# Rows of GpSimd joined by VectorE in the first shell of the first batch, and one row of logits per step issued behind the fill

**Trace summary.** The page is one execution under the profiler, slowest core; times in us unless marked ns, Lnnn a source line. Parts: engine busy times, 40 slices in busy tenths (PEclk is TensorE's granted clock), DMA queues, the critical chain, the costliest instruction groups (busy, mean ns, idle before and its releaser), DMA issues.

```text
span 509.5 us, 11468 instructions
## 1 busy us (share of the span) xinstructions
PE 494.6 (97%) x3274; PEld 312.1 (61%) x3274; DVE 349.5 (69%) x922; ACT 272.8 (54%) x889; POOL 214.8 (42%) x189
## 2 busy tenths in 40 slices
PE   8989999999999999999999999999999999999992
PEld 7557574766657555575747556665747666575530
DVE  5758675677847775677847776677756778477526
ACT  6888453664626544564727555464536646265510
POOL 2334214184533824275332934357241845338200
PEclk9999999999999999999999999999999999999997
DMA  7899959999699979999699997999699996997031
GB/s 239 279 357 350 375 182 285 332 348 366 186 342 335 372 255 273 340 346 368 190 322 340 373 329 211 334 337 377 198 306 356 357 365 172 340 338 249 15 69 41
DMA packets 145088, 147.14 MB, mean 289 GB/s; under 512 B 54960, under 2 KB 104112, under 8 KB 145072
## 3 DMA queue, kind: packets, MB, share of 16 engines
q1 hardware_dynamic: 145072, 146.95, 89.4%
HBM read 142.74 MB, written 4.19 MB: 288 GB/s over the span
## 4 chain that ended last, share of the span: by engine, by line
PE 96%; ACT 2%; DVE 1%; issue 0%; POOL 0%; POOLq 0%
PE Y L747 45%; PE FB L699 25%; PE MB L724 20%; PE Y L664 1%; PE MB L734 1%; PE Y L666 1%; PE Y L640 1%; ACT A L415 1%; ACT K L428 1%; PE MB L650 0%; PE FB L650 0%; ACT L445 0%; PE FB L734 0%; ACT K L420 0%; PE Y L650 0%
## 5 line engine op out<-in xcount | busy, mean ns | idle before, releaser
L747 PE MATMUL Y<-K,Z 128*64 128x512 f32 x1024 | 231.9, 598 | 0.0
L428 ACT ACTIVATE K<-MB 128x512 f32<-128x512 f32 (+3 forms) x288 | 149.6, 525 | 93.2 <-PE MB L724 90.7
L341 POOL TENSOR_TENSOR K<-K,A 128x512 f32<-128x512 f32 x96 | 122.1, 1279 | 138.4 <-DVE K L528 137.8
L528 DVE TENSOR_TENSOR FB<-FB,K 128x512 f32<-128x512 f32 (+1 forms) x224 | 126.9, 580 | 60.4 <-PE FB L699 58.1
L747 PEld LDWEIGHTS Y<-K,Z 128*64 128x64 f32 x1024 | 68.5, 136 | 124.2 <-issue 124.2
L724 PE MATMUL MB<-ident,K 128*128 128x128 f32 x960 | 140.6, 273 | 1.1 <-ACT K L428 1.0
L535 DVE CUSTOM_DVE_ANT_0 K<-FB,A 128x512 f32<-128x512 f32 (+1 forms) x224 | 126.4, 575 | 7.7
L699 PE MATMUL FB<-ident,L 128*128 128x128 f32 x768 | 113.4, 275 | 0.3 <-DVE deg_parts L535 0.2
L724 PEld LDWEIGHTS MB<-ident,K 128*128 128x128 f32 x960 | 111.1, 140 | 3.0 <-issue 2.6
L699 PEld LDWEIGHTS FB<-ident,L 128*128 128x128 f32 x768 | 87.5, 140 | 27.2 <-issue 18.6
L528 DVE TENSOR_TENSOR K<-FB,K 128x512 f32<-128x512 f32 x96 | 66.0, 688 | 51.7 <-PE FB L699 51.6
(11 more groups left out here) (67 smaller groups left out, 207.9 us busy)
## 6 DMA issues: line engine op xcount, KB each, us to landing
K<-in_adj SPq DMA_DIRECT2D x80, 1024.0 KB, 9.1
L<-in_adj SPq DMA_DIRECT2D x96, 512.0 KB, 6.8
Z<-in_x SPq DMA_DIRECT2D x32, 128.0 KB, 7.0
HY<-in_x SPq DMA_DIRECT2D x8, 512.0 KB, 8.8
out<-HY SPq DMA_DIRECT2D x7, 512.0 KB, 4.9
out<-HY SPq DMA_DIRECT2D x2, 256.0 KB, 2.6
K<-in_L_gnn_U SPq DMA_DIRECT2D x1, 128.0 KB, 2.9
ws<-in_L_gnn_w_scale SPq DMA_DIRECT2D x1, 0.5 KB, 4.2
```

The lines of the kernel that those rows point to most:

```text
L341: pool.tensor_tensor(K[:, I, S, t, :], K[:, I, S, t, :], A[:, a_at[n]:a_at[n + 1]], ALU.mult).then_inc(pool_joined, 1)
L428: act.activation(K[:, S, I, t, 0:P * w], MB[:, j % NMB, 0:P * w], ACT.Copy, accum_out=deg_parts[:, W * S + t, part:part + 1]).then_inc(mir ...
L528: dve.tensor_tensor(goal, bank, own, ALU.add).then_inc(add_done, 1)
L747: last = pe.matmul(Y[C * h:C * (h + 1), k, :], Z[:, W * R + t, :], K[:, R, 2 * k + h, t, :], start=(R == 0 and t == 0), stop=(R == NS - 1 ...
```

**Timings so far.**

| what | value |
|---|---|
| time, median of 3 (lowest to highest) | 513.07 us (512.1 to 513.4) |
| profiled execution: time / span | 511.34 us / 509.5 us |
| TensorE busy | 494.6 us (97%) |
| VectorE, ScalarE, GpSimd busy | 349.5, 272.8, 214.8 us |
| granted TensorE clock, mean | 0.994 |
| DMA traffic | 147.14 MB, mean 289 GB/s |
| chain that ended last | PE 96%, ACT 2%, DVE 1% |

**Reference program.**

```python
# x: (8, 2048, 64), adj: (8, 2048, 2048), U: (2048, 16), all f32
Ws = 0.5 * (adj + swapaxes(adj, -1, -2))
A = sigmoid(U @ U.T)                       # the same for all 8 batches
K = Ws * A
deg = maximum(K.sum(-1), 1e-12); d = rsqrt(deg)
K = K * d[:, :, None] * d[:, None, :]
out = layernorm(x + w_scale * einsum('bnm,bmc->bnc', K, x))   # over the 64 channels
```

**Modification.** The rows of POOL_JOINS in the first row of squares are named LEAD (six rows, of fills 3, 5, 7, 9, 11 and 13). In the first batch alone VectorE joins and sums them as it does its own, signalling row_summed; GpSimd's product and ScalarE's sum of these rows are left out there. In the steps 1 to 16 of the first batch the last row of logits of the step is issued after the step's fill.

```diff
@@ -40,6 +40,8 @@
 
     POOL_JOINS = [n for n, (_, I, S, t, _, _) in enumerate(ROWS) if I < S and t % 2 == 0]
     DVE_JOINS = [n for n in range(NR) if n not in POOL_JOINS]
+
+    LEAD = [n for n in POOL_JOINS if ROWS[n][1] == 0]
     NPJ, NDJ = len(POOL_JOINS), len(DVE_JOINS)
 
     NFB, NMB, NL = 3, 3, 3
@@ -387,7 +389,7 @@
                         centre(b - 1)
                     if not last:
                         for n in POOL_JOINS:
-                            if ROWS[n][0] == f:
+                            if ROWS[n][0] == f and not (first and n in LEAD):
                                 join(b, n, first)
                 if not first and not last:
                     finish(b - 1)
@@ -416,7 +418,7 @@
 
             def sum_row(b, n):
                 _, I, S, t, _, _ = ROWS[n]
-                act.wait_ge(pool_joined, b * NPJ + up_to(POOL_JOINS, n) + 1)
+                act.wait_ge(pool_joined, b * NPJ + up_to(POOL_JOINS, n) + 1 - len(LEAD))
                 act.activation(K[:, I, S, t, :], K[:, I, S, t, :], ACT.Copy,
                                accum_out=deg_parts[:, W * I + t, S:S + 1]).then_inc(row_summed, 1)
 
@@ -478,7 +480,7 @@
                                 copy_turned(b, j)
                     if not last:
                         for n in POOL_JOINS:
-                            if ROWS[n][0] + ROW_SUM_LAG == s:
+                            if ROWS[n][0] + ROW_SUM_LAG == s and not (first and n in LEAD):
                                 sum_row(b, n)
                     if not first and not last and s == STD_AT:
                         deviation(b - 1)
@@ -517,14 +519,14 @@
                 dve.wait_ge(right_copied, c + 1)
                 dve.tensor_copy(UL[LOW, columns_of(c)], UT[LOW, 1, columns_of(c)]).then_inc(low_copied, 1)
 
-            def add(b, n):
+            def add(b, n, first):
                 f, I, S, t, w, at = ROWS[n]
                 bank = FB[:, f % NFB, at:at + P * w]
                 own = K[:, I, S, t, CH - P * w:CH]
                 if I < S and t == 0:
                     dve.wait_ge(w_loaded[I, S], (b + 1) * 16)
                 dve.wait_ge(fill_turned, b * NF + f + 1)
-                goal = own if n in POOL_JOINS else bank
+                goal = own if n in POOL_JOINS and not (first and n in LEAD) else bank
                 dve.tensor_tensor(goal, bank, own, ALU.add).then_inc(add_done, 1)
 
             def join(b, n, first):
@@ -535,7 +537,8 @@
                 dve.tensor_tensor_reduce(out=K[:, I, S, t, CH - P * w:CH], in0=FB[:, f % NFB, at:at + P * w],
                                          in1=A[:, a_at[n]:a_at[n + 1]], scale=1.0, scalar=0.0,
                                          op0=ALU.mult, op1=ALU.add,
-                                         accum_out=deg_parts[:, W * I + t, S:S + 1]).then_inc(dve_joined, 1)
+                                         accum_out=deg_parts[:, W * I + t, S:S + 1]).then_inc(
+                    row_summed if n in POOL_JOINS else dve_joined, 1)
 
 
             LAST_ENTRY = [max((int(not own), j) for j, (_, own, kind, what) in enumerate(ENTRIES)
@@ -600,9 +603,9 @@
                     if not last:
                         rows = [n for n in range(NR) if ROWS[n][0] == f]
                         for n in rows:
-                            add(b, n)
+                            add(b, n, first)
                         for n in rows:
-                            if n in DVE_JOINS:
+                            if n in DVE_JOINS or first and n in LEAD:
                                 join(b, n, first)
                     for R in range(NS):
                         if not last and SUM_AT[R] == f:
@@ -676,7 +679,9 @@
                         return
                     b, f = b - 1, f + NF
                 before = max(n for n in range(NR) if ROWS[n][0] == f - NFB)
-                if before in DVE_JOINS:
+                if is_zero(b) and before in LEAD:
+                    pe.wait_ge(row_summed, up_to(POOL_JOINS, before + 1))
+                elif before in DVE_JOINS:
                     pe.wait_ge(dve_joined, b * NDJ + up_to(DVE_JOINS, before + 1))
                 else:
                     pe.wait_ge(add_done, b * NR + before + 1)
@@ -762,11 +767,16 @@
                         for R, k in GROUPS_AT[s]:
                             products(b, R, k)
                     if first:
-                        for n in range(NR):
-                            if s == 0 and ROWS[n][0] < LOGITS_FIRST or (ROWS[n][0] - LOGITS_FIRST) // LOGITS_RATE == s:
-                                logits(n)
+                        rows = [n for n in range(NR) if s == 0 and ROWS[n][0] < LOGITS_FIRST
+                                or (ROWS[n][0] - LOGITS_FIRST) // LOGITS_RATE == s]
+
+                        for n in rows[:-1] if s else rows:
+                            logits(n)
                     if not last:
                         turn(b, s)
+                    if first and s:
+                        for n in rows[-1:]:
+                            logits(n)
                     for j, (step, own, kind, _) in enumerate(ENTRIES):
                         if step == s and (not first if not own else not last):
                             if kind == "mirror":
```

**Effect.** The edit hardly moved the run time (-0.27%).

| | before | after |
|---|---|---|
| time, median (lowest to highest) | 512.71 us (512.1 to 513.4) | 510.91 us (510.71 to 511.85) |
| ratio, 95% interval | 1 | 0.9973 (0.9963 to 0.9984) |
| span of the profiled execution | 509.5 us | 508.7 us |
| VectorE, ScalarE, GpSimd busy | 349.5, 272.8, 214.8 us | 353.1, 270.4, 207.2 us |

The kernel became faster by 0.27%, about 1.4 us (0.8 to 1.9 by the interval); the two medians taken by themselves differ by 1.80 us.

What follows compares the result with a forecast made beforehand. TensorE carries the first 15 to 40 us without quite setting the pace, held by ScalarE and its round trip; from 60 us it is always busy. Gains of 0.5 + 2.0 = 2.5 us give 510.6 us, range 509.0 to 512.8.

Steps and rivals of the forecast that it cites:

- ScalarE's row sums: First batch: six sums off ScalarE, 0.63 us each plus 0.2 us read, 5 us in all; about 2 us should return.
- The failed step: First batch's ordinary steps: one logits row behind the fill shortens 1.37 us to about 1.30, 0.5 us over some eight steps.
- VectorE's price: First shell: six joins of 0.69 us; 12 fills at about 1.47 us, 17.6 us, fit within TensorE's 21 us.
- a delay from VectorE as the way to a slower kernel: VectorE falls behind, holds three fill banks, delays next shell's degrees and first products: about 514.5 us; slower given 0.06.
- GpSimd was off the path: First batch: GpSimd's six products were off the path; no gain was counted for removing them.

**Why the prediction was right, and where its sum was off.**

The forecast was 510.6 us (509.0 to 512.8), faster by 2.5 us, and the measured time is 510.91 us, faster by about 1.4 us (0.8 to 1.9). It gave 0.68 to a gain of over 0.3% and 0.26 to a change within 0.3%; the measured 0.27% (0.16 to 0.37%) lies on the side that it held less likely. That the time itself is only 0.3 us off is in part luck: the 2.5 us were taken from 513.07 us, the median of three executions, and the kernel before, over seven, took 512.71.

Below, "the first products" are TensorE's first matmuls of K with the scaled x, and their time is counted from the start of the first fill, the first four transposes into FB: 36.35 us before, 34.46 after.

**The main cause, ScalarE's row sums: the mechanism was right.** The forecast took the six row sums of the first shell (0.63 us and a read of 0.198 us each, the second on the page of the profile before) for what stalls TensorE between 15 and 40 us. With VectorE joining these rows and the logits in the old order, the first products come 1.27 us earlier than before, and the time falls by 0.14%. With the new order and the old joins they come 0.15 us later and the time is the same (ratio 1.0001). With the new order and the six sums simply left out, they come 1.89 us earlier, exactly as in the kernel after. So the main cause is that the six sums are off ScalarE: with the new order on both sides, leaving them out is worth 36.50 - 34.46 = 2.04 us. The forecast's 2.0 us for them is nearly that, but with the old order they are worth only 1.27 us, and the 2.0 us was judged as a share of 5 us of sums and not added up from stalls, so the match is in part luck.

**The failed step: 0.07 us from each of some eight steps, because one row behind the fill would feed ScalarE evenly.** The forecast had 0.5 us from this. Alone, the new order gave none of it: the first products came 0.15 us later, and 2.04 - 0.15 = 1.89 us is the whole gain there, against the forecast's sum of 2.5. The spacing of the early fills did not move: it is 1.37 us before and after. Here is one turn in the kernel after, TensorE and ScalarE from its timeline:

```profile
15.98 0.38 PE L667 MATMUL Y<-HY 128*128 128x512 bf16 x1
16.10 1.10 ACT L417 ACTIVATE A<-Y 128x512 f32<-128x512 f32 x2 [0.27 <-PE Y L669]
16.19 0.38 PE L669 MATMUL Y<-HY,K 128*128 128x512 bf16 x1
...
17.35 0.38 PE L667 MATMUL Y<-HY 128*128 128x512 bf16 x1
```

The row issued at 15.98 goes into the second of the two sigmoids in the ScalarE line, which ends at 17.20; only then may the row two later enter the same bank, at 17.35. Logits of 0.43 us, about 0.2 us to ScalarE, a sigmoid of 0.60 us and 0.15 us back make 1.37 us, to within 0.01 us, and the kernel before, with both rows ahead of the fill, has the same 1.37. The forecast held that this way round would fit into 1.30 us once the two rows came apart. With the logits of four steps written to four banks in turn instead of two, the spacing there fell to 1.30 us, TensorE's own work, as the forecast had wanted from two. The Trainium skill (PSUM — Partial Sum Buffer, Specifications (TRN2)) gives PSUM eight banks per partition. This kernel's Y, FB and MB take 2 + 3 + 3 banks, so the kernel with four banks borrowed two of MB; ahead of the table load described below, its trace lists no wait of TensorE for a bank of MB.

**What the order did bring instead.** The fill no longer waits for the last row of logits of its step, so fill 1 comes 0.49 us earlier, once. With the order changed alone, this lead is 0.48 us at fill 8 and gone at fill 11, behind the row sums: a sum with its read, 0.8 us, runs ahead of two sigmoids there, and TensorE stalls 0.43 us. At fill 15 it is 0.36 us again, but the row of logits still owed is paid back as they run out, and fill 17 comes 0.15 us late. TensorE's listed waits for sigmoids from 13 to 40 us come to 2.0 us, against 1.9 before. Where the sums are gone, the order lowers these waits from 1.4 to 0.7 us and adds 35.08 - 34.46 = 0.62 us to the gain of the joins. That this is near the forecast's 0.5 us is luck, as it does not come from the spacing of the steps. The two parts of the change are not a sum of two terms: +0.15 and -1.27 us alone, -1.89 together.

**VectorE's price was rightly judged.** The forecast had 1.47 us for each of twelve fills, 17.6 us, against some 21 us available, and a delay from VectorE as the way to a slower kernel. VectorE got full (4.57 of 5 us in 15 to 20 and in 20 to 25 us), but from 10 to 52 us no wait of TensorE for it is left. With the six joins left out, and GpSimd's six products back, the first products come at the same 34.46 us.

**GpSimd was off the path, as said.** In that same kernel its six products, 7.7 us of work, changed nothing. The Trainium skill (SBUF — State Buffer, SBUF: two separate sides) has VectorE and GpSimd shut each other out of a shared port where VectorE reads two operands from SBUF. VectorE's adds here read one from PSUM, and the trace agrees: from 13 to 40 us an add of 128x512 takes 700 ns in the kernel where GpSimd makes the six products, and 696 in the kernel after, where it makes none.

**What is left ahead of the products.** By fill 17, when both kernels have issued all logits, 27.17 - 25.54 = 1.63 us of the gain is made, and 0.26 us comes after it. What still holds TensorE there is ScalarE, whose mirror copies stand behind the table load of the first square root; after:

```profile
42.45 1.28 ACT L447 ACT_TABLE_LOAD   x1
...
44.67 0.41 PE L729 MATMUL MB<-ident,K 128*128 128x128 f32 x2 [0.86 <-ACT K L430]
```

This wait of TensorE was 0.69 us before and is 0.86 after. In both kernels it is the longest between fill 17 and the products.

**What to carry to other kernels.**

Take work off the engine that the stalls end on, even if the engine that gets it looks full: the price is read from whether anyone then waits for that engine. A reordering that gives one engine a lead can be worth nothing while a second engine sets the pace (here +0.15 us) and something once that one is relieved (here -0.62 us), so the parts of a change are tried alone and together. Where two engines pass a bank to and fro, add up the whole way round (production, both hand-overs, consumption) before expecting a finer interleave to shorten it. Here four banks shortened the step from 1.37 to 1.30 us, and another order over the same two did not.

**What the runs showed of the hardware.**

The 26 transposes that warm TensorE up took from 4.56 to 5.81 us in the six profiled executions, with the same work ahead of them. The windows view of TensorE alone (busy and count, granted clock, DMA share, GB/s), before and then after:

```profile
3.50:4.50 1.00, 1.00 (x7) 1.00 0.15 17
4.50:5.50 1.00, 1.00 (x11) 1.00 0.65 117
```

```profile
4.50:5.50 1.00, 1.00 (x7) 1.00 0.78 238
5.50:6.50 1.00, 1.00 (x6) 1.00 1.00 373
6.50:7.50 1.00, 1.00 (x10) 1.00 1.04 397
```

The pace rises from about 7 transposes in a microsecond to 10 or more after 4.5 us in the one and only after 6.5 us in the other, while the column of the granted clock shows 1.00 (2.4 GHz) in both from the start; the column doesn't show this rise, the counts do. By it alone two executions differ by up to 1.25 us, nearly as much as the whole change is worth. The profiled execution of the kernel before had the shortest warm-up of the six, and its 511.34 us lies below all seven timed ones (512.1 to 513.4). That is why the spans of two single profiles (0.8 us apart here) say less than the same stretch measured from the first fill (1.89 us).
